# Decoder layer with a mixture of experts: the last weighted additions moved to one engine

### Which function is being tuned?

```python
top_vals, top_idx = jax.lax.top_k(logits, TOPK)          # TOPK = 2
rw = jax.nn.softmax(top_vals.astype(jnp.float32), axis=-1)
onehot = jax.nn.one_hot(top_idx, NEXP, dtype=xt.dtype)   # NEXP = 16
cw = jnp.einsum('tk,tke->te', rw, onehot)
...
out_e = jnp.einsum('tef,efh->teh', gated, Wd) + bd[None]
out = jnp.einsum('teh,te->th', out_e, cw)
...
x = x + _L0_ffn_ref(_layernorm(x, axis=-1), ...)
```

### What was edited?

VectorE makes the second weighted addition for all tiles, 64 additions in all where it made 48. ScalarE's 16 multiplications and GpSimd's 16 additions are left out, and SyncE waits for VectorE alone before it stores a chunk.

```diff
@@ sync
             for c in range(YCH):
-                sp.wait_ge(s["f_r"], YT // 2 * (c + 1))
-                sp.wait_ge(s["f_p"], YT // 2 * (c + 1))
+                sp.wait_ge(s["f_r"], YT * (c + 1))
                 sp.dma_start(out_t[:, YT * c:YT * (c + 1), :], X[:, YT * c:YT * (c + 1), :])\
                     .then_inc(s["out_done"], 16)
@@ gpsimd
             for n in range(NSLOT // IN * IN, NSLOT):
                 y_scatter(n, n % IN)
-            for i in range(1, TILES, 2):
-                pool.wait_ge(s["f_w"], i // 2 + 1)
-                pool.wait_ge(s["f_s"], i + 1)
-                pool.tensor_tensor(X[:, i, :], X[:, i, :], Y01[:, i, 0, :], ALU.add).then_inc(s["f_p"], 1)
@@ scalar
-            for c in range(YCH):
-                act.wait_ge(YIN[c], 16)
-                for i in range(YT * c + 1, YT * (c + 1), 2):
-                    act.activation(Y01[:, i, 0, :], Y01[:, i, 0, :], ACT.Copy, scale=RW[:, 1, i:i + 1])\
-                        .then_inc(s["f_w"], 1)
@@ vector
                 for i in range(YT * c, YT * (c + 1)):
                     dve.scalar_tensor_tensor(out=X[:, i, :], in0=Y01[:, i, 1, :], scalar=RW[:, 0, i:i + 1],
                                              in1=X[:, i, :], op0=ALU.mult, op1=ALU.add).then_inc(s["f_s"], 1)
-                for i in range(YT * c, YT * (c + 1), 2):
+                for i in range(YT * c, YT * (c + 1)):
                     dve.wait_ge(s["f_s"], i + 1)
                     dve.scalar_tensor_tensor(out=X[:, i, :], in0=Y01[:, i, 0, :], scalar=RW[:, 1, i:i + 1],
                                              in1=X[:, i, :], op0=ALU.mult, op1=ALU.add).then_inc(s["f_r"], 1)
```

### What does the profiler show before the change?

How to read it: one execution, slowest core, us unless ns; L and a number is a source line. 1 busy time by engine, 2 the same in 40 slices (tenths; PEclk the granted TensorE clock), 3 DMA queues, 4 the chain that set the end, 5 groups by cost and what they waited for, 6 DMA issues and landing times.

```text
span 659.4 us, 12978 instructions
## 1 busy us (share of the span) xinstructions
PE 530.4 (80%) x3216; PEld 293.6 (45%) x3217; DVE 474.6 (72%) x1339; ACT 330.6 (50%) x708; POOL 359.1 (54%) x455
## 2 busy tenths in 40 slices
PE   1895978858879897888797889998789999999600
PEld 0584634522425252625252436564355565666300
DVE  4677735885577778687878767878877777777790
ACT  3862673265677676767676342533233344444420
POOL 4758260252946768677768532546633343333496
PEclk9997997969999799899999969999999999999955
DMA  8913000009500101010101123444966433444947
GB/s 307 315 68 25 0 6 0 1 9 311 165 0 7 66 1 65 6 65 1 64 1 66 41 57 57 83 110 132 202 154 104 96 80 82 94 95 99 338 172 255
DMA packets 93417, 62.62 MB, mean 95 GB/s; under 512 B 68339, under 2 KB 78711, under 8 KB 93241
## 3 DMA queue, kind: packets, MB, share of 16 engines
q1 hardware_dynamic: 73976, 44.04, 24.5%
q0 software_dynamic: 6864, 16.86, 7.8%
q10 hardware_dynamic: 12528, 1.14, 2.0%
HBM read 27.97 MB, written 25.56 MB: 81 GB/s over the span
## 4 chain that ended last, share of the span: by engine, by line
PE 51%; DVE 23%; ACT 8%; issue 8%; POOL 4%; DMA 3%; ACTq 1%; DVEq 0%; SPq 0%; POOLq 0%
PE bank L1196 5%; PE bank L1010 4%; PE bank L1212 4%; PE bank L1334 3%; PE bank L1335 3%; PE bank L1337 3%; ACT AR L818 3%; DVE AR L1620 3%; PE bank L999 3%; PE bank L1344 2%; PE bank L1226 2%; PE bank L1353 2%; PE bank L1037 2%; PE bank L1354 2%; PE bank L1057 2%
## 5 line engine op out<-in xcount | busy, mean ns | idle before, releaser
L680 POOL DMA_INDIRECT y_rows<-AR,CST x79 | 93.1, 1178 | 127.6 <-ACT AR L918 69.1
L907 ACT ACTIVATE AR<-AR 128x256 f32<-128x256 f32 x79 | 32.9, 417 | 120.0 <-DVE AR L1860 120.0
L637 POOL DMA_INDIRECT xs_rows<-AR,SLOT x64 | 63.2, 988 | 33.8 <-issue 18.8
L558 POOL TENSOR_TENSOR W<-STG,W 128x512 f16<-128x512 f32 (+1 forms) x48 | 55.3, 1157 | 47.4 <-ACT W L721 45.7
L1620 DVE RECIPROCAL AR<-bank 128x512 f32<-128x512 f32 x16 | 53.7, 3354 | 17.9 <-PE bank L1196 17.8
L818 ACT ACTIVATE AR<-bank 104x1024 f32<-104x1024 f32 (+1 forms) x48 | 48.4, 1021 | 32.6 <-PE bank L1180 32.6
L1876 DVE TENSOR_TENSOR AR<-bank,AR 128x256 f16<-128x256 f32 x79 | 33.6, 425 | 41.6 <-ACT AR L911 41.6
L1608 DVE TENSOR_REDUCE MX<-bank 128x8 f32<-128x616 f32 x64 | 48.4, 794 | 16.3 <-PE bank L1145 16.1
L1344 PE MATMUL bank<-ID,AR 128*128 128x128 f32 x158 | 32.2, 285 | 13.7 <-DVE AR L1871 13.7
L1196 PE MATMUL bank<-AR,VCUR 104*32 104x512 f32 (+1 forms) x256 | 36.7, 676 | 6.9 <-ACT AR L818 5.7
L719 ACT ACTIVATE STG<-W 128x512 f32<-128x512 f32 (+1 forms) x48 | 29.9, 622 | 22.2 <-POOL W L558 20.7
(11 more groups left out here) (253 smaller groups left out, 1390.4 us busy)
## 6 DMA issues: line engine op xcount, KB each, us to landing
W<-in_wexp SPq DMA_DIRECT2D x16, 768.0 KB, 5.7
W<-y_rows SPq DMA_DIRECT2D x8, 1024.0 KB, 14.1
X<-in_x SPq DMA_DIRECT2D x4, 1024.0 KB, 11.9
out<-X SPq DMA_DIRECT2D x8, 512.0 KB, 3.9
CST<-in_cst SPq DMA_DIRECT2D x1, 1309.0 KB, 8.5
CST<-xs_rows ACTq DMA_DIRECT2D x79, 1.0 KB, 1.7
y_rows<-AR,CST POOLq DMA_INDIRECT x79
xs_rows<-STG SPq DMA_DIRECT2D x9, 129.0 KB
```

The costliest lines, as they stand in the source:

```text
L558: pool.tensor_tensor(w[:, 1], STG[:, q], w[:, 0], ALU.subtract).then_inc(s["w_split"], 1)
L637: pool.indirect_dma_start(xs_rows, bass.IndirectOffsetOnAxis(ap=SLOT[:, par, k, j:j + 1], axis=0), RB[:, par, j, :], None, bounds_check=XS ...
L680: pool.indirect_dma_start(y_rows, bass.IndirectOffsetOnAxis(ap=NIX[:, k:k + 1], axis=0), CY[:, k, :], None, bounds_check=TOPK * NTOK - 1, ...
```

### What were the times without the change?

| | us |
|---|---|
| median of 3 executions | 662.04 (658.87 to 667.83) |
| the profiled execution, its own time | 661.61 |
| span of its trace | 659.4 |
| PE busy | 530.4 (80%) |
| DVE busy | 474.6 (72%) |
| POOL busy | 359.1 (54%) |
| ACT busy | 330.6 (50%) |

### Faster or slower?

The kernel now needs 0.73% less time.

| | before | after |
|---|---|---|
| median, us | 661.94 (12 runs) | 657.40 (12 runs) |
| ratio, 95% interval | | 0.9927 (0.9905 to 0.9950) |
| span of the profiled execution | 659.4 | 662.2 |
| VectorE's first weighted addition starts | 622.53 | 628.61 |
| from there to the end of the span | 36.9 | 33.6 |

The kernel became 0.7% faster, some 4.8 us (3.3 to 6.3). The profiled execution of the changed kernel is one of its disturbed ones, at 663.97 us; it came to the tail 6 us late, so tails are compared from VectorE's first addition on. The part that the diff changes is 3.3 us shorter in this pair of traces. Another 0.4 us lies outside the span: the time of an execution is 2.2 us above its span before and 1.8 after; why is not shown.

What follows compares the result with a forecast made beforehand. VectorE's 64 additions bound the tail: 25.3 us from 622.6 to about 648.0, last store to about 652, plus 1.5, a span of about 653.3, 6 us less. From 662.0 that gives 656.0 us, 8 in 10 between 651 and 661.

Steps and rivals of the forecast that it cites:

- the main mechanism: Tail: with VectorE making all additions, chunks are finished from 625.8 us on and stores leave earlier; span 6 us less.
- a last scatter of 17.07 us: Tail before the change: GpSimd's last scatter, 625.39 to 642.46 us, delays its first addition to 642.47 and so the stores.
- VectorE's pace: Tail: VectorE's 64 additions at 0.396 us each take 25.3 us from 622.6, ending at about 648.0.
- The other side: Tail: reads and writes beside the additions slow them to 0.55 us each, giving about 665 us; held unlikely.
- the last store: End of the tail: issued at 648.0 us, takes 0.37 + 3 to 4 us, ends at about 652.
- a tie with the held scatter: End: the long scatter, if held by VectorE's stream, ends near 648.8; with 2 to 3 us to land, also 653.
- The 1.5 us: End of the span: time to close after the last store has landed, 1.5 us before and after the change.

### Why was the prediction right, and the term that was off?

The forecast was 656.0 us, 6 us less than before, within 2%; 657.4 was measured, a gain of 4.8 us (3.3 to 6.3). The direction and the main mechanism hold: without GpSimd's share the chunks are complete sooner, and the stores leave during the additions. The 6 us lie inside the interval, yet the pair of traces shows a term that was mis-sized. From VectorE's first addition to the last addition of all, 30.85 us became 25.42, 5.4 less as forecast. From there to the end of the span 6.0 us became 8.2, where the forecast had 5.3. That makes 3.3 us less in the traces instead of 6.1. The time outside the span fell by 0.4 more, which was not forecast; the rest up to the 4.8 measured is within the interval and open.

**The main cause of the gain.** In the kernel before, half of the second additions were GpSimd's, and GpSimd did not finish one while VectorE made its own. VectorE's 48 additions took 19 us, and only after them came GpSimd's 16, at 0.68 us each, 10.9 us in a row. No chunk was complete before them, so the 4 MB of stores started at 643.97 and SyncE waited 25.9 us for GpSimd. With all 64 additions on VectorE at 0.396 us, 6.3 us more of its time replace those 10.9, and chunks are complete from the start. The first store left 3.3 us after the first addition instead of 21.4. With the changed kernel's stores held back until all additions were done (25.5 us behind the first), the ratio to before was 1.0051 instead of 0.9927. The early stores are therefore what the change lives on; fewer operations at the end would not have made it faster. They left while loads still ran: the slowest took 11.1 us from issue to landing, the median 4.7, and the end did not wait for them.

**What held GpSimd.** The prediction put the late start of its additions down to a last scatter of 17.07 us that stood in front. The scatter was indeed held by VectorE's stream, as was supposed: in the changed kernel, with a longer stream, it lasted 23.83 us and ended 0.84 us after VectorE. But taking it away frees nothing. In the kernel before with the scatters of the padding slots left out, GpSimd's first addition was itself held about 15 us, and the time fell by only 2.6 us (ratio 0.9961). That this step was wrong did not hurt the forecast, since the change takes GpSimd's additions out altogether. Loads that fill the DMA engines were not the cause: when VectorE waited for GpSimd first, the scatters took 0.97 us beside 378 GB/s of transfers. The hold does not begin with the stream: two scatters that started 1.5 us into VectorE's additions, one in the kernel before and one in the run with the stores held, took 1.01 and 1.00 us, and the one after each was held. Why these passed is open.

The Trainium skill, "SBUF — State Buffer", section "Who interferes with whom", says that a VectorE instruction with two SBUF inputs contends with a GpSimd instruction that reads SBUF. The traces agree: both VectorE's additions and GpSimd's have two inputs in SBUF, and GpSimd's first, in the kernel before without the padding scatters, ended at 643.49, after VectorE's last at 642.91. No run changed VectorE's instruction, so the traces show that its stream holds GpSimd, not that the second input is the reason. The box on DMAs from GpSimd's queue, in the section "SBUF: two separate sides" of the same page, tells of VectorE's two-port mode alone; here a stream of two-input additions held a scatter for 23.83 us.

**VectorE's pace.** 64 x 0.396 = 25.3 us was forecast, and 25.4 came (628.61 to 654.03). The other side, additions slowed to 0.55 us by transfers beside them, did not occur.

**The end, which was mis-sized.** The prediction let the span end 5.3 us behind VectorE: 3.4 to 4.4 us for the last store and 1.5 to close, and a tie with the held scatter. The store needed 3.5 us or less, and the close behind SyncE is only 0.4 us where SyncE is last. The 1.5 us were no fixed cost: 1.2 of them were SyncE waiting for GpSimd's drain, the engine's last instruction, which ends 5.8 us behind its last operation. And the held scatter does not tie with the last store but comes behind it, because that drain follows it. In the changed kernel's trace the sum is 0.84 for the held scatter, 0.31, 0.98 for a second one behind it, 5.8 for the drain and 0.3 to close, 8.2 us in all. The changed kernel without the scatters of padding slots ended 3.4 us behind VectorE and took 655.19 us, ratio 0.9886; with a memset of one element on GpSimd added at the end, the span ended 6.0 us behind VectorE and the ratio was 0.9948. So about 2.7 us of possible gain, by the timed ratios, are lost to scatters that write nothing for this input and to the drain behind them (4.8 us by the traces). How many scatters are still to come when the additions start differs between the traces, and its share in the median is open.

### What carries over to other kernels?

Splitting two-input additions in SBUF between VectorE and GpSimd won nothing here: in these traces GpSimd's part ran only after VectorE's was over, so count both parts as a sum, and look for one operation that lasts exactly as long as the other engine's stream. Release each store by the engine that finishes its chunk early, because the overlap of stores and additions was worth 8 us here, more than the whole gain. Read the instructions at the block's end to see which engine arrives last, and keep GpSimd's last operation away from the end: even an operation of 0.09 us there costs 2.6 us.

### What did the runs show of the hardware that was not expected?

- GpSimd's drain at the end of the block ended 5.6 to 5.8 us after its last operation when that came in the tail: 5.8 and 5.6 behind additions, 5.8 behind a scatter, and 5.6 behind a memset of one element. When the last operation came earlier, among the loads and the last expert work, 7.3 to 7.9 us passed, at no cost to the time.
- Instructions that follow each other on VectorE at 0.396 us, while each is listed at 0.476 to 0.479, left GpSimd no gap once it was held: one scatter of 0.97 us lasted 23.83 us through nearly 60 of them, and the additions were not slowed by it. Two scatters that started 1.5 us into such additions still took 1.01 and 1.00 us. In the expert stage, where VectorE has pauses, the scatters kept to 0.97 us.
